# A graph kernel whose neighbour counts run up to twelve groups ahead, with the tail in another order and the 350-wide one-hots as two-operand instructions

### What does this kernel compute?

```python
# layer 0
e = (edge_feat @ We1 + be1) @ We2 + be2                 # 16 -> 256 -> 128
msg = relu(e + x[src])
pooled = segment_sum(msg, dst, num_segments=3125)
h = (1.0 + eps) * x + pooled
h = relu(bn(h @ Wm1 + bm1)) @ Wm2 + bm2
x = layernorm(x + bn(h))
# layer 1
out1 = x @ W1 + b1
aggr = segment_sum(x[src], dst, num_segments=3125)
out = layernorm(x + out1 + aggr @ W2 + b2)
```

### What was edited?

- The plan counts one extra group in each of twelve slots (slots 40, 44, ... 84), so from there the counts run ahead of the messages and end twelve slots earlier. Slots with two counted groups take up to 8 pairs, slots with one 12, and slots with none 14.
- A pair may enter a sum as soon as its destination columns are counted and its destination block will be through within a few slots; the eviction waits for the destination's own rows. Chunks 5 and 6 are held out of the sums: once the counting is over, their pairs go straight into the two PSUM banks that the counts used, within the main loop.
- The tail is written out: one fixed order of the last two blocks' layers with pairs between, and the output in the order of chunks 5, 0, 1, 2, 3, 4, 6.
- The bias of `node_y` and `node_out1` is the first matmul of its sum and no longer the last.
- The last group's sum, relu and message matmul go tile by tile, and the last tile gathers only its 5 real edges.
- The 350-wide one-hots are made two tiles at a time by a two-operand instruction (700 elements, both operands broadcast views), into two buffers by turns; before, one scalar-operand instruction a tile wrote into one buffer. The larger buffer is paid for by a DMA descriptor scratch of 8192 bytes.

The diff, cut to its core (a line of "..." marks what is left out; the output helpers only index by `ORDER`):

```diff
         self.d0, self.d1 = min(d for d, _ in pairs), max(d for d, _ in pairs) + 1
+        if slot is not None:
+            self.evict_slot = min(max(slot + 1, NODE_SLOT[self.d1 - 1] + READY), GROUPS)
         assert sorted({d for d, _ in pairs}) == list(range(self.d0, self.d1))
 FILL = 36
 LEAST = 12
+LATER = 4
+ROOM = [FILL + 6, FILL, FILL - 12]
+EXTRA_FROM, EXTRA_EACH, EXTRAS = 40, 4, 12
+def counted_in():
+    found, at = [], 0
+    for u in range(GROUPS):
+        n = 2 if u >= EXTRA_FROM and (u - EXTRA_FROM) % EXTRA_EACH == 0 and u < EXTRA_FROM + EXTRAS * EXTRA_EACH else 1
+        found.append(list(range(at, min(at + n, GROUPS))))
+        at = min(at + n, GROUPS)
+    return found
+COUNTED = counted_in()
+COUNT_SLOT = {v: u for u, vs in enumerate(COUNTED) for v in vs}
+HOLD_FROM = COUNT_SLOT[GROUPS - 1] + 1
+HELD = (5, 6)
 def plan():
     left = {(d, b) for d in range(BLOCKS) for b in range(BLOCKS)}
     sums, fill = [], [[] for _ in range(GROUPS)]
     now, todo = None, []
     for u in range(GROUPS):
-        room = FILL
-        while room >= PARTS:
+        room = ROOM[len(COUNTED[u])]
+        held = sorted(((d, b) for d, b in left if d // ZONES in HELD and u >= HOLD_FROM
+                       and NODE_SLOT[b] + READY <= u), key=lambda p: p[::-1])[:room // PARTS]
+        fill[u] += [(None, pair) for pair in held]
+        left -= set(held)
+        room -= PARTS * len(held)
+        while room >= PARTS and u < GROUPS - 1:
             if not todo:
-                if len(sums) >= 2 and u < sums[-2].end_slot + 2:
-                    break
-                there = {c: sorted((d, b) for d, b in left if d in zones(c)
-                                   and max(NODE_SLOT[d], NODE_SLOT[b]) + READY <= u) for c in range(CHUNKS)}
+                there = {c: sorted((d, b) for d, b in left if d in zones(c) and c not in HELD
+                                   and NODE_SLOT[b] + READY <= u and NODE_SLOT[d] + READY <= u + 1 + LATER
+                                   and COUNT_SLOT[last_group(d)] < u) for c in range(CHUNKS)}
                 c = max(there, key=lambda c: len(there[c]))
-                if len(there[c]) < LEAST:
+                if len(there[c]) < LEAST or len(sums) >= 2 and u < sums[-2].evict_slot + 1:
                     break
...
     if todo:
-        now.end(now.pairs[:-len(todo)], GROUPS - 1)
+        now.end(now.pairs[:-len(todo)], GROUPS - 2)
     return sums, fill, left | set(todo)
 SUMS, FILLERS, LEFT = plan()
 EVICT = {}
 for s in SUMS:
-    EVICT.setdefault(min(s.end_slot + 1, GROUPS), []).append(s)
+    EVICT.setdefault(s.evict_slot, []).append(s)
...
         for c, b in itertools.product(range(CHUNKS - 1), range(BLOCKS)):
-            if (b, c) in taken or any((d, b) in LEFT for d in zones(c)):
+            if c in HELD or (b, c) in taken or any((d, b) in LEFT for d in zones(c)):
                 continue
...
 FAR = FAR_COLUMN // (GROUP * CWIN) - 1
-RING_END = (FAR - 2) // RING * RING
+RING_END = (COUNT_SLOT[FAR] - 2) // RING * RING
...
-        WORK = 6656
+        WORK = 6656 + GROUP * CCOLS // 2
         work = sb("work", [P, WORK])
...
         ef_p = edge.take(PARTS * SEG, BF16).rearrange("p (k q c) -> p k q c", k=2, q=PARTS)
-        mv = edge.take(GROUP * CCOLS // 2, F16).rearrange("p (j c) -> p j c", j=GROUP)
+        mv = edge.take(GROUP * CCOLS, F16).rearrange("p (g j c) -> p g j c", g=2, j=GROUP)
         ob = edge.take(2 * (GROUP - 1) * BLOCK // 2, F16).rearrange("p (g j b) -> p g j b", g=2, j=GROUP - 1)
...
         psG = [bank(4), bank(5)]
-        ACC_BANK = [4, 5, 6, 7, 2, 0, 1]
+        ACC_BANK = [4, 5, 6, 7, 0, 2, 3]
         psV = bank(7)
         gE = bank(7)
         banks = [(n, min(n + BANK, NODES)) for n in range(0, NODES, BANK)]
         def node_banks(q):
-            return (bank(6), bank(7)) if q < BLOCKS - 1 else (bank(2), bank(3))
+            return (bank(6), bank(7)) if q < BLOCKS - 1 else (bank(0), bank(1))
...
-        def node_y(pe, q):
+        def node_y(pe, q, parts=True):
             _, psY = node_banks(q)
-            pe.wait_ge(r_done, q + 1)
             if 0 < q < BLOCKS - 1:
                 pe.wait_ge(res_done, q)
+                if parts:
+                    pe.wait_ge(rest_done, q)
+            nc.tensor.matmul(psY[:, 0:D], brow[:, 3, :], brow[:, 0, :], start=True, stop=False)
+            pe.wait_ge(r_done, q + 1)
             for h in range(HALVES):
-                nc.tensor.matmul(psY[:, 0:D], rT[:, h, :], wm2[:, h, :], start=(h == 0), stop=False)
-            nc.tensor.matmul(psY[:, 0:D], brow[:, 2, :], brow[:, 0, :], start=False, stop=True).then_inc(y_done, 1)
+                mm = nc.tensor.matmul(psY[:, 0:D], rT[:, h, :], wm2[:, h, :], start=False, stop=(h == HALVES - 1))
+            mm.then_inc(y_done, 1)
...
             _, psY = node_banks(q)
-            pe.wait_ge(x1T_done, q + 1)
             if q:
                 pe.wait_ge(res_done, q)
                 if parts:
                     pe.wait_ge(rest_done, q)
-            nc.tensor.matmul(psY[:, D:3 * D], x1T[:, :], w12T, start=True, stop=False)
-            nc.tensor.matmul(psY[:, D:2 * D], brow[:, 2, :], brow[:, 1, :], start=False, stop=True).then_inc(o1_done, 1)
+            pe.wait_ge(y_sb, q + 1)
+            nc.tensor.matmul(psY[:, D:3 * D], brow[:, 3, :], brow[:, 1:3, :].rearrange("p k d -> p (k d)"), start=True, stop=False)
+            pe.wait_ge(x1T_done, q + 1)
+            nc.tensor.matmul(psY[:, D:3 * D], x1T[:, :], w12T, start=False, stop=True).then_inc(o1_done, 1)
...
                 t = u * GROUP + j
-                pool.indirect_dma_start(gathered_tile(u, j), None, x, bass.IndirectOffsetOnAxis(idx[:, t:t + 1], 0))\
-                    .then_inc(gathered[u % RING], 16)
+                n = min(P, EDGES - t * P)
+                pool.indirect_dma_start(gathered_tile(u, j)[0:n, :], None, x,
+                                        bass.IndirectOffsetOnAxis(idx[0:n, t:t + 1], 0))\
+                    .then_inc(gathered[u % RING] if u < GROUPS - 1 else end_rows[j], 16)
...
                                       start=first and k == 0, stop=last and k == PARTS - 1)
+            return mm
+        def acc(c):
+            return bank(ACC_BANK[c])
+        LAST = BLOCKS - 1
+        opened = set()
+        def free(pe, c):
+            if c < 2:
+                pe.wait_ge(evicted[c], sum(s.bank == c for s in SUMS))
+            elif c == 2:
+                pe.wait_ge(x1T_done, BLOCKS - 1)
+            elif c == 3:
+                pe.wait_ge(res_done, BLOCKS - 1)
+                pe.wait_ge(rest_done, BLOCKS - 1)
+            elif c == 4:
+                pe.wait_ge(x1T_done, BLOCKS)
+            else:
+                pe.wait_ge(copied, TILES)
+        def add_pairs(pe, pairs):
+            for d, b in pairs:
+                c = d // ZONES
+                if c not in opened:
+                    free(pe, c)
+                mm = products(acc(c), d, b, c not in opened, (d, b) == (zones(c)[-1], LAST))
+                opened.add(c)
             return mm
...
                     pe.wait_ge(added, v)
-                pe.wait_ge(msg_done, v + 1)
+                if v < GROUPS - 1:
+                    pe.wait_ge(msg_done, v + 1)
                 for j in range(GROUP):
+                    if v == GROUPS - 1:
+                        pe.wait_ge(end_msg, j + 1)
                     mm = nc.tensor.matmul(psP, gathered_tile(v, j), od[:, v % 2, j, :],
...
                     pe.wait_ge(mv_done, t + 1)
-                    nc.tensor.matmul(psA[j % 2], own[j], mv[:, j, :], start=True, stop=False,
+                    nc.tensor.matmul(psA[j % 2], own[j], mv[:, u % 2, j, :], start=True, stop=False,
                                      skip_group_check=True).then_inc(mv_used, 1)
...
                 for s, (d, b) in FILLERS[u]:
+                    if s is None:
+                        pe.wait_ge(lo_done, b + 1)
+                        add_pairs(pe, [(d, b)])
+                        continue
                     if (d, b) == s.pairs[0]:
...
             for u in range(GROUPS):
-                counts(u, (0, 1))
+                for v in COUNTED[u][:1]:
+                    counts(v, (0, 1))
                 if u:
                     sums(u - 1)
-                counts(u, (2, 3))
+                for v in COUNTED[u][:1]:
+                    counts(v, (2, 3))
                 node_pe_counts(pe, u)
+                for v in COUNTED[u][1:]:
+                    counts(v, (0, 1))
+                    counts(v, (2, 3))
                 if u + 1 < GROUPS:
...
                 dve.wait_ge(sum_mm, s.index + 1)
+                dve.wait_ge(res_done, s.d1)
                 z0, z1 = s.d0 % ZONES * D, s.d0 % ZONES * D + (s.d1 - s.d0) * D
...
                                         .to_broadcast([P, GROUP, BLOCKS]), ALU.is_equal).then_inc(mvc_done, 1)
-                for j in range(GROUP):
+                for j in (0, 2):
                     t = v * GROUP + j
```

(262 more changed lines are left out.)

### What did one profiled run look like?

The page is one execution under the profiler, slowest core; times in us unless marked ns, Lnnn a source line. Parts: engine busy times, 40 slices in busy tenths (PEclk is TensorE's granted clock), DMA queues, the critical chain, the costliest instruction groups (busy, mean ns, idle before and its releaser), DMA issues.

```text
span 584.5 us, 14427 instructions
## 1 busy us (share of the span) xinstructions
PE 492.3 (84%) x4288; PEld 395.4 (68%) x4288; DVE 407.1 (70%) x1712; ACT 327.8 (56%) x814; POOL 409.6 (70%) x423
## 2 busy tenths in 40 slices
PE   1299999998998888787877998898998988988991
PEld 0167677776776676566755876685777876867891
DVE  4697767768778867577776677767667777676353
ACT  1276666647656656455655565555555656564325
POOL 6777777777777777777777777777777777776000
PEclk9999999999567885598987888986987997899996
DMA  7623332333323332232333333232332333332003
GB/s 240 160 76 93 77 87 77 87 79 87 93 75 84 82 87 70 78 92 70 88 82 84 81 86 79 76 86 72 79 90 74 85 81 79 86 79 60 1 20 93
DMA packets 74337, 49.05 MB, mean 84 GB/s; under 512 B 53464, under 2 KB 67214, under 8 KB 74126
## 3 DMA queue, kind: packets, MB, share of 16 engines
q0 software_dynamic: 13312, 27.29, 16.6%
q1 hardware_dynamic: 60941, 20.77, 14.4%
HBM read 36.18 MB, written 1.60 MB: 65 GB/s over the span
## 4 chain that ended last, share of the span: by engine, by line
POOL 46%; PE 23%; issue 17%; DVE 8%; DMA 2%; ACT 1%; SPq 1%; DVEq 0%; ACTq 0%
POOL work L776 43%; PE ps L832 6%; PE ps L810 6%; PE ps L847 4%; POOL AT L776 3%; DVE work L909 2%; PE ps L567 1%; DMA work<-in_x,idx 1%; PE ps L822 1%; PE ps L636 1%; PE ps L587 1%; DMA bases<-in_first 1%; DVE work L941 1%; DVE work L899 1%; ACT work L1125 1%
## 5 line engine op out<-in xcount | busy, mean ns | idle before, releaser
L776 POOL DMA_INDIRECT work<-in_x,idx x336 | 329.7, 981 | 103.6 <-issue 101.5
L965 ACT CAST AT<-ps 128x350 f32 x416 | 197.0, 474 | 101.2 <-PE ps L850 63.6
L847 PE MATMUL ps<-work 128*128 128x350 f16 x416 | 141.2, 381 | 18.8 <-ACT AT L965 10.8
L909 DVE TENSOR_SCALAR work<-work 128x350 f16<-128x350 f16 x416 | 109.4, 319 | 22.4 <-PE ps L847 22.0
L832 PE MATMUL ps<-work 128*128 128x39 f32 x672 | 111.3, 323 | 7.2 <-issue 7.1
L832 PEld LDWEIGHTS ps<-work 128*128 128x128 f32 x672 | 104.0, 236 | 16.8 <-issue 11.2
L810 PE MATMUL ps<-AT 128*128 128x128 bf16 (+1 forms) x1575 | 111.5, 232 | 0.0
L941 DVE TENSOR_TENSOR work<-ps,work 128x512 f32<-128x512 f32 x84 | 57.9, 689 | 72.4 <-DMA work<-in_x,idx 72.1
L810 PEld LDWEIGHTS ps<-AT 128*128 128x128 f16 (+1 forms) x1575 | 103.2, 106 | 0.5
L847 PEld LDWEIGHTS ps<-work 128*128 128x128 f16 x416 | 55.9, 134 | 60.9 <-ACT AT L965 33.5
L776 POOL DMA_INDIRECT AT<-in_x,idx x80 | 78.9, 986 | 24.4 <-issue 23.8
(11 more groups left out here) (118 smaller groups left out, 463.8 us busy)
## 6 DMA issues: line engine op xcount, KB each, us to landing
work<-work SPq DMA_DIRECT2D x312, 32.0 KB
work<-in_x,idx POOLq DMA_INDIRECT x336
work<-in_efT SPq DMA_DIRECT2D x52, 64.0 KB
hT<-in_xT SPq DMA_DIRECT2D x1, 1600.0 KB, 11.3
xb<-in_x SPq DMA_DIRECT2D x25, 64.0 KB, 2.3
out<-work SPq DMA_DIRECT2D x6, 256.0 KB
AT<-in_x,idx POOLq DMA_INDIRECT x80
AT<-in_rows SPq DMA_DIRECT2D x1, 512.0 KB, 4.0
```

The source lines that it names most:

```text
L776: pool.indirect_dma_start(gathered_tile(u, j), None, x, bass.IndirectOffsetOnAxis(idx[:, t:t + 1], 0))\
L847: nc.tensor.matmul(psA[j % 2], own[j], mv[:, j, :], start=True, stop=False, skip_group_check=True).then_inc(mv_used, 1)
L909: nc.vector.tensor_scalar(mv[:, j, :], iota[:, 0:CCOLS], m_key[:, t:t + 1], None, ALU.is_equal).then_inc(mv_done, 1)
L965: nc.scalar.copy(AT[:, :, bass.ds(base[j], CWIN)], psA[j % 2].rearrange("p (a w) -> p a w", w=CWIN)).then_inc(copied, 1)
```

### How long did it take before?

| what | value |
|---|---|
| median of 3 runs | 589.29 us (587.49 to 589.77) |
| the profiled execution's own time | 586.26 us |
| its span | 584.5 us |
| granted TensorE clock, mean | 0.869 |
| busy: PE, DVE, ACT, POOL | 84%, 70%, 56%, 70% |
| chain that ended last, largest shares | POOL 46%, PE 23%, issue 17%, DVE 8% |

### What did the forecast say?

The prediction took gathers to bound the main loop and TensorE to set the end; about 9.5 us gained at the end, with 1 us allowed for the doubled counts, gave 580.5 us, range 574 to 587.

### What happened to the run time?

Change in run time: +18.6%.

| | before | after |
|---|---|---|
| median | 589.14 us (6 runs, 587.49 to 589.77) | 700.29 us (6 runs, 691.36 to 702.74) |
| ratio | | 1.1864, 95% interval 1.1815 to 1.1913 |
| span of the profiled execution | 584.5 us | 689.6 us |
| gathers on GpSimd, all 416 | 329.7 + 78.9 = 408.6 us | 413.3 + 107.5 = 520.8 us |
| start of the last gather | 537.4 us | 649.8 us |

The kernel became 18.6% slower; the ratio leaves out two of the six executions after, of 701.92 and 702.74 us, in which the chip was in a slower state. The last gather starts 112.4 us later and the part behind it is 7.3 us shorter; that is the 105.1 us between the spans.

A forecast was written before the change was run, and what follows sets the result against it.

The forecast's parts named there:

- What bounds the loop: Main loop: the stream of gathers; VectorE's sum waits 72.1 us for rows, GpSimd only 0.3 us of issue between gathers.
- The cost of the new one-hots: VectorE in the main loop: at most about 0.9 us each, 1.8 a group against 1.28, with 0.7 us of waiting to spend.
- The tail: After the main loop, where TensorE sets the end: sum of the gains about 9.5 us.
- the earlier start of the last block's first layer: End of the kernel: this layer, at 545.87 us before, to start some 3.5 us sooner.
- The time from these parts to the first chunk's output: End of the kernel: chunk 5, opened early, needs only about 8 pairs after 554.25, so output starts about 6 us sooner.
- The pairs behind the last message sum: Pair matmuls left for the end: 25 to 40 fewer, 4.5 to 7 us of TensorE.
- if TensorE keeps ahead: Condition on the 9.5 us: TensorE stays ahead of VectorE's 2.2 us a chunk after the first output.
- The doubled counts: Main loop: they load TensorE where it is already busy 89.7 of 100 us; 1 us allowed.
- the adverse case that the prediction named: Main loop: twelve double counts run buffers dry, gathers slip 1.3 us each, 15.6 in all, about 595 us; slower by over 0.5%: 0.06.
- The wait inside it: Main loop, adverse case: each of the twelve double counts stalls TensorE on ScalarE's copies.
- The forecast's sign: Whole kernel: faster by over 0.5% at 0.87, within 0.5% 0.07, slower by over 0.5% 0.06.

### Why was the prediction wrong?

**The main cause.** The 350-wide one-hots were turned from a scalar-operand instruction into one with two operands, both in SBUF. A gather on GpSimd that starts while such instructions run on VectorE, or up to 0.3 us before them, nearly always ends only behind them: of the 98 gathers beside them that were over 0.1 us too long, 89 ended 0.81 to 0.83 us behind one. A gather alone takes 0.94 us. The 416 gathers took 520.8 us instead of 408.6, the gathers set the pace of the main loop, and the kernel lost 112.4 us up to the last gather. Put alone into the kernel before, the new instruction gave 697.4 us (before, on that chip, 585.75). With its second operand, the key, read from PSUM instead, the same instruction with the same 0.88 us gave 590.7. The key was then also f32 and not f16, which no run separates from its place. With the scalar-operand form put back into the changed kernel, the gathers returned to 407.3 us.

**What bounds the loop: right.** The prediction said that the stream of gathers sets the loop's pace and that GpSimd waits for nothing but issue. That held before and after, with 0.3 us of issue a gather both times.

**The cost of the new one-hots: the step that failed.** The prediction bounded the instruction at 0.9 us (0.881 measured) and set 1.8 us a group against 1.28, to be paid from VectorE's 0.7 us a group of waiting. That account was right for VectorE and left out the engine that bounds: it held the gather's 0.98 us fixed. The failed term is the one that is missing: nothing was set for what the one-hots do to a gather, and it was 112.2 us. The trace before already had a sign. Its gathers were 0.944 us in the median and up to 1.38, and those overlapped for 0.9 us or more by the scalar-operand one-hots exceeded 0.944 by 0.24 us. A mean of 981 ns above a floor of 940 is time in which something holds the engine, and the change touched that something.

The Trainium skill, "SBUF — State Buffer", section "Who interferes with whom", says that a VectorE instruction with two SBUF inputs contends with a GpSimd instruction that reads SBUF, and that one with at most one SBUF input outside the two-port modes does not. The runs agree on both sides: 697.4 us with the key in SBUF and 590.7 with it in PSUM. The same section of the Trainium skill infers that descriptor generation needs the write interface, and gives this as the reason why `tensor_tensor`, which takes only the read interface, was not seen to stall a DMA. For a gather by index, whose rows in the profile have the index tile as an input (`work<-in_x,idx`), the measurement decides otherwise, at 0.81 us more in the mean for each gather overlapped.

**The tail: right in kind, short in size.** Predicted were 9.5 us; measured from the last gather on, 7.3 us (47.1 to 39.8), and with the scalar-operand one-hots put back it was 39.9 us as well. Of the terms, the earlier start of the last block's first layer was put at 3.5 us; counted from the last gather's start it came 1.7 us sooner (6.8 us for 8.5), and the block's parts 2.3 us sooner (14.6 for 16.9). The time from these parts to the first chunk's output was to shrink by about 6 us and shrank by 6.5 (7.45 to 0.95). Together the first chunk's output came 8.8 us sooner, 15.5 us after the last gather's start and not 24.3. The pairs behind the last message sum fell from 137 to 101, 36 fewer where 25 to 40 were estimated. The condition "if TensorE keeps ahead" failed: VectorE still waited 0.6 us before the third chunk and 1.8 us before the sixth, and the output took 24.2 us where it had taken 22.8.

**The doubled counts: 1 us allowed, masked in the outcome.** Twelve slots of the changed kernel count two groups of edges. In it GpSimd waited 2.7 us for message sums, as the slow gathers left TensorE room. With short gathers the same doubling made GpSimd wait 37.1 us, and the kernel without the two-operand one-hots took 608.9 us, 3.8% over the kernel before; without the doubling as well it took 595.1. So the adverse case that the prediction named, double counts that starve the gathers' buffers, is real and larger than its 15.6 us: the last gather started 30 us later. The wait inside it was another one, though. It named TensorE's wait for ScalarE's copies; over 200 us of the loop TensorE's counting matmuls waited 10.4 us for those (6.2 before) and 19.4 us for VectorE's one-hots (1.5 before). And it isn't what made this result: the prediction put the case at 595 us, and 700 was measured for a reason that it doesn't hold. The forecast's sign was wrong for the rest of the change taken alone too, as the 7.3 us of the end don't pay for 30 us in the loop. The kernel with neither the doubling nor the two-operand one-hots was still 1.3% slower than the one before: its last gather started 2.9 us later and its end was 6.7 us longer, with 193 pairs behind the last message sum for 137. Which of the other parts of the change this belongs to wasn't taken apart.

### What carries over to other kernels?

Where gathers by index on GpSimd set the pace, price a VectorE instruction by what it does to the gathers as well as by its own time: 0.88 us twice a group on an engine with slack cost 1.1 us a group on the one without, nearly all of it in about one gather a group. Compare a gather's mean with its shortest, and read GpSimd and VectorE side by side in the timeline; where both operands must be tensors, one of them in PSUM took the cost away. A two-operand one-hot that began 0.3 us or more after a gather's start cost that gather nothing, but no run here tried to place them so. And a gain at the end bought with work inside the loop has to be checked against the loop's slack as it will be after the change, since one slow part can hide what another costs.

### What did the runs show of the hardware?

- A gather by index took 0.94 us alone and 2.71 us when a pair of two-operand one-hots of 700 elements, both operands in SBUF, began 0.2 us after it. Met by the pair in its first 0.3 us or before (104 gathers), it took 1.21 us more in the mean; met later (52 gathers), 0.005 us more.
- The gathers so held mostly ended a fixed time behind a one-hot: 89 of 98 at 0.81 to 0.83 us. Beside the scalar-operand one-hots of the kernel before, 22 of the 44 gathers that were over 0.1 us too long ended 0.11 to 0.15 us behind one, and 4 at 0.80 to 0.83 us.
- The sum of 512 f32 elements, with one operand in PSUM and one in SBUF and 0.69 us long, did not hold a gather in the kernel before: the 86 gathers that it met in their first 0.3 us or before took 0.944 us in the mean.
- The hold did not end between neighbouring instructions: four of 350 elements in a row kept one gather for 2.85 us. Their records overlap by 0.08 us each.
- Two-operand instructions of 700 f16 elements took 0.88 us and of 350 elements 0.51 us, so 1.05 ns for each further element; the f32 sum of 512 (0.69 us) lies on the same line. With the key in PSUM the 700 took as long (0.877 us). The scalar-operand form of 350 elements took 0.32 us.
- A descriptor scratch of 8192 bytes made no gather longer: 407.3 us for all of them with it, 408.6 without.
